# The neighbour network's last layer: one product for both token groups, and the halves put in place by VectorE

## The diff under test

The last layer reads both halves of H2 as one array of 64 columns per neighbour, and takes both token groups at once, with all six columns of the weight: 15 products of 64x6 in place of 60 of 32x3. The result lies in 64 partitions, six values per neighbour, the two groups side by side. VectorE adds the bias in two operations of 64 partitions each; the second one moves the second group's values to partitions 64 to 127. So that the partitions of all that follows agree, the middle two of the four token groups change places in the products before (`at`) and in the loads of the distances.

```diff
-    m_.V, ... = ev("mix_V", ["cl", "z", "mx", "xy", "rc", "nw", "wt"]), ...
+    m_.V, ... = ev("mix_V", ["cl", "za", "z", "mx", "xy", "rc", "nw", "wt"]), ...
...
-                        at = 64 * (q // 2) + 2 * k + q % 2
+                        at = 64 * (q % 2) + 2 * k + q // 2
...
-            hv = [p_.H2[p].rearrange("p (c k) -> p c k", k=16) for p in range(2)]
+            hv = PT[:, 1024:2048].rearrange("p (c k) -> p c k", k=16)
             for k in range(15):
                 if k % 4 == 0:
                     yield
                     w.wait_ge(*m_.A.at("k1", c))
-                for p in range(2):
-                    for q in range(2):
-                        rows = slice(64 * p + 32 * q, 64 * p + 32 * q + 32)
-                        x = e.matmul(pb[rows, 3 * k:3 * k + 3], hv[p][:, :, k], wcm[:, 3 * q:3 * q + 3], start=True, stop=True)
+                x = e.matmul(pb[0:64, 6 * k:6 * k + 6], hv[:, :, k], wcm[:, :], start=True, stop=True)
...
-            b3 = pb[:, 0:45].rearrange("p (k j) -> p k j", j=3)
+            bq = pb[0:64, 0:90].rearrange("p (k q j) -> p k q j", q=2, j=3)
+            bc3 = bcm[:, :].unsqueeze(1).to_broadcast([128, 15, 3])
             yield
             w.wait_ge(*m_.P.at("z", c))
             w.wait_ge(*m_.A.at("ex", c - 1))
+            e.tensor_tensor(z3[0:64], bq[:, :, 0, :], bc3[0:64], ALU.add).then_inc(*m_.V("za"))
             if i:
-                e.tensor_tensor(z3, b3, bcm[:, :].unsqueeze(1).to_broadcast([128, 15, 3]), ALU.add).then_inc(*m_.V("z"))
+                e.tensor_tensor(z3[64:128], bq[:, :, 1, :], bc3[64:128], ALU.add).then_inc(*m_.V("z"))
...
-                at = 128 * i + 64 * (q // 2)
+                at = 128 * i + 64 * (q % 2)
                 e.dma_start(p_.lb[32 * q + 16:32 * q + 17, :].rearrange("a (c k) -> a c k", k=16),
-                            dscr[at:at + 64, :].rearrange("(c u) k -> u c k", u=2)[q % 2:q % 2 + 1]).then_inc(*p_.rel("rel"))
+                            dscr[at:at + 64, :].rearrange("(c u) k -> u c k", u=2)[q // 2:q // 2 + 1]).then_inc(*p_.rel("rel"))
```

More of the change, by code:

```diff
@@ L432, in _program @@
     m_.X = ev("mix_X", ["x"])
-    m_.V, m_.V0 = ev("mix_V", ["cl", "z", "mx", "xy", "rc", "nw", "wt"]), ev("mix_V0", ["z"])
+    m_.V, m_.V0 = ev("mix_V", ["cl", "za", "z", "mx", "xy", "rc", "nw", "wt"]), ev("mix_V0", ["z"])
     m_.G = ev("mix_G", ["ux", "uy", "u4"])
@@ L1226, in mix @@
             w.wait_ge(*m_.A.at("ex", c - 1))
+            e.tensor_tensor(z3[0:64], bq[:, :, 0, :], bc3[0:64], ALU.add).then_inc(*m_.V("za"))
             if i:
-                e.tensor_tensor(z3, b3, bcm[:, :].unsqueeze(1).to_broadcast([128, 15, 3]), ALU.add).then_inc(*m_.V("z"))
+                e.tensor_tensor(z3[64:128], bq[:, :, 1, :], bc3[64:128], ALU.add).then_inc(*m_.V("z"))
             else:
-                e.tensor_tensor(z3, b3, bcm[:, :].unsqueeze(1).to_broadcast([128, 15, 3]), ALU.add).then_inc(*m_.V0("z"))
+                e.tensor_tensor(z3[64:128], bq[:, :, 1, :], bc3[64:128], ALU.add).then_inc(*m_.V0("z"))
                 w.wait_ge(*PV.at("ns", 0))
+                w.wait_ge(*m_.V.at("za", c))
                 w.wait_ge(*m_.V0.at("z", c // NT))
```

## The computation

```
h = gelu(rel @ W1 + b1)          # 17 -> 64, per token and neighbour
h = gelu(h @ W2 + b2)            # 64 -> 64
coord = tanh(h @ Wc + bc)        # 64 -> 2
logit = h @ Wm + bm              # 64 -> 1, then a softmax over the neighbours
```

## Where the time went without the edit

| what | value |
|---|---|
| time, median of 3 runs | 1378.53 us (1375.97 to 1386.25) |
| profiled execution's own time | 1381.84 us |
| its span | 1379.9 us |
| granted TensorE clock, mean | 0.931 |
| PE matmul busy | 1229.8 us (89%), 18497 instructions |
| PE weight load busy | 799.7 us (58%) |
| VectorE busy | 1002.5 us (73%) |
| ScalarE busy | 819.7 us (59%) |
| GpSimd busy | 910.9 us (66%) |

### Its profile

The page is one execution under the profiler, slowest core; times in us unless marked ns, Lnnn a source line. Parts: engine busy times, 40 slices in busy tenths (PEclk is TensorE's granted clock), DMA queues, the critical chain, the costliest instruction groups (busy, mean ns, idle before and its releaser), DMA issues. The chain is left out here.

```text
span 1379.9 us, 47049 instructions
## 1 busy us (share of the span) xinstructions
PE 1229.8 (89%) x18497; PEld 799.7 (58%) x18497; DVE 1002.5 (73%) x4442; ACT 819.7 (59%) x2193; POOL 910.9 (66%) x1321
## 2 busy tenths in 40 slices
PE   6778788898999998999889999998999999999896
PEld 3334454565666665656556565755656565757654
DVE  4877888878777778797686877978888775464432
ACT  3332253557576666668475656767584657666754
POOL 5454777787867677787685676776857476674541
PEclk8686788999999999999999999999999999999998
DMA  6000101101010000000010010100001010101000
GB/s 177 2 1 7 33 10 29 26 16 28 10 30 10 23 17 16 20 18 22 8 29 8 14 25 7 29 8 23 15 7 33 10 35 12 33 16 31 4 2 8
DMA packets 27256, 29.35 MB, mean 21 GB/s; under 512 B 12142, under 2 KB 22287, under 8 KB 27026
## 3 DMA queue, kind: packets, MB, share of 16 engines
q0 software_dynamic: 8336, 16.73, 4.7%
q1 hardware_dynamic: 18690, 9.51, 2.6%
HBM read 24.91 MB, written 2.29 MB: 20 GB/s over the span
## 5 line engine op out<-in xcount | busy, mean ns | idle before, releaser
L1883 POOL DMA_INDIRECT sb<-table,sb x240 | 241.7, 1007 | 82.3 <-issue 51.4
L1041 DVE TENSOR_TENSOR_SCAN ps<-ps,sb 128x47 f32<-128x47 f32 (+3 forms) x1024 | 271.0, 265 | 29.8 <-ACT sb L1455 1.5
L1033 DVE TENSOR_TENSOR ps<-sb,ps 128x24 f32<-128x24 f32 (+3 forms) x1024 | 193.2, 189 | 14.7
L542 PE MATMUL ps<-sb 128*128 128x512 bf16 x585 | 179.5, 418 | 7.7 <-ACT sb L1668 3.2
L1743 POOL TENSOR_TENSOR sb<-sb 128x1 f32<-128x1 f32 x128 | 73.1, 573 | 133.0 <-DVE sb L976 132.3
L610 PE MATMUL ps<-sb 32*32 32x32 f32 x2032 | 69.8, 208 | 38.3 <-DVE sb L1013 37.4
L610 PEld LDWEIGHTS ps<-sb 32*32 32x32 f32 x2032 | 40.9, 108 | 108.6 <-DVE sb L1013 70.8
L621 PEld LDWEIGHTS ps<-sb 32*32 32x32 f32 x2032 | 40.9, 107 | 93.2 <-DVE sb L1049 52.7
L982 DVE TENSOR_TENSOR sb<-ps,sb 128x128 f32<-128x128 f32 x112 | 32.1, 288 | 79.5 <-PE ps L708 25.6
L542 PEld LDWEIGHTS ps<-sb 128*128 128x128 bf16 x585 | 55.3, 106 | 59.6 <-issue 16.5
L1379 ACT ACTIVATE sb<-ps 128x128 f32<-128x128 f32 x128 | 35.1, 276 | 86.8 <-PE ps L565 86.4
(11 more groups left out here) (316 smaller groups left out, 3506.3 us busy)
## 6 DMA issues: line engine op xcount, KB each, us to landing
sb<-table,sb POOLq DMA_INDIRECT x240
sb<-in_cs SPq DMA_DIRECT2D x16, 128.0 KB
table<-sb SPq DMA_DIRECT2D x17, 64.0 KB, 1.5
sb<-dscr SPq DMA_DIRECT2D x64, 2.0 KB
out<-sb SPq DMA_DIRECT2D x16, 64.0 KB
sb<-in_x SPq DMA_DIRECT2D x3, 256.0 KB, 5.4
sb<-in_wex SPq DMA_DIRECT2D x1, 512.0 KB, 4.1
sb<-in_rvx SPq DMA_DIRECT2D x1, 512.0 KB, 3.9
```

What stands on the lines that cost most here:

```text
L542: e.matmul(b[:, 0:512], onesb[:, :], onesb[:, :].unsqueeze(1).to_broadcast([128, 4, 128]), start=True, stop=True)
L1033: e.tensor_tensor(at(psP, p + ROW - 3 - 2 * m, [ROW, 3], [2, m], [1, 2]), AC[:, row(n, k), :, HIST - 2 * m:HIST].rearrange("p r (a b) -> p ...
L1041: e.tensor_tensor_scan(at(psD, 16 + k + COMB * skip, [COMB, 3 * ROW - skip]), at(psP, p + skip, [1, 3 * ROW - skip]), Q[:, i % 32, skip:3 ...
L1883: e.indirect_dma_start(GA[:, k, :], None, table[0:128 * i + 128, :] if i else table0, bass.IndirectOffsetOnAxis(u[:, k:k + 1], 0)).then_in ...
```

## Timing with the edit

Slower: a run takes 1.6% more time than it did.

The changed kernel took 1410.01 us (median of 10 runs, 1399.54 to 1414.37) against 1385.39 us for the one before (10 runs): the ratio is 1.0165, 95% interval 1.0124 to 1.0206. It is slower, by some 23 to 25 us.

A forecast was written before the change was run, and what follows sets the result against it. PE was taken as nearly the whole limit; about 15 us of PE work removed, two thirds counted as 10 us, less 1 us for VectorE: 1378.5 - 9 = 1369.5 us, range 1358 to 1382.

The forecast's parts named there:

- 35 to 45 ns for a record: Last layer's 30 added 64-column records a tile: estimated between 70 ns (128 columns) and 17 ns (32), 1.05 to 1.35 us a tile.
- what was removed: Last layer's 1920 matmul records, 60 products a tile: 34.7 us of PE, 2.17 us a tile, 17 ns a record.
- the expected gain: PE in the last layer: 0.8 to 1.1 us won a tile, 13 to 18 us in 16 tiles.
- PE's time decides here: Where the change acts, PE is nearly the whole limit: busy 271 to 279 us of each 300 us, in fixed order.
- The rule that two thirds of PE's time count: PE idles 7 to 10% on other engines, so about 15 us of removed PE work counts as 10 us.
- One more addition per tile of 0.2 us: VectorE between products and tanh: 16 times 0.2 us is 3.3 us of work, charged as 1 us of time.
- The other side that was named: Last layer's 30 records don't overlap, 100 ns each, 3 us a tile: 1394 us; slower by over 1% had chance 0.08.

## Review

### Why the prediction was wrong

The prediction was 1369.5 us in a range of 1358 to 1382 us, with a chance of 0.08 for slower by over 1%. The kernel took 1410.01 us where the one before took 1385.39, 24.6 us more.

**The main cause: 64 strided columns, loaded in one place.** In the changed kernel the last layer has 15 products per tile, in float32, two records each; the weight is 64 values per partition that lie 16 values (64 bytes) apart in H2. A record takes 115 to 120 ns, the products' line in the profile 59.1 us of PE where the 60 small products took 36.9 us. With adjacent values in place of the strided ones and nothing else changed (the outputs are then not the network's), a record took 63 ns, the line 36.2 us and the kernel 1382.28 us, as much as the kernel before (1383.39 us beside it). The 60 small products read with the same stride, but they lay in four column groups of the array and their loads ran beside each other: with only 32 strided columns loaded, all in one place, a record took 61 ns; four groups in turn came every 17 ns, about 61 / 4. The change read each value once and not twice, half the columns in all, but put one place where there were four at once: per neighbour and record pass, 115 ns against 4 times 17 = 68 ns. When the 15 products alternated between two column halves, still strided, a record took 61 ns and the kernel 1381.42 us. Removing either the stride or the single place removes the loss.

The Trainium skill states both halves. "SBUF — State Buffer", section "Specifications (TRN2)", says that SBUF is read in lines of 16 bytes and that full bandwidth needs at least two hits in a line; the stride here puts one value in each, and the runs agree at full clock, 115 against 61 to 63 ns. "TensorEngine Tiling (Array Packing)", section "Key Properties", says that different tiles can load weights and multiply in parallel; the runs agree, 61 against 115 ns for the same strided weights.

**The step that failed: 35 to 45 ns for a record.** I priced it as half of a 128-column record, read as 70 ns from one pair of records at 797.86 us in the timeline of before. That distance held one weight load and not two: the pair's first load had started 0.21 us ahead of its product, beside the product of another line (first line below). The same line of the program elsewhere in that trace, its loads and its products, and the group behind it:

```profile
797.65 0.41 PEld L857 LDWEIGHTS ps<-sb 128*128 128x128 f32 x2
...
554.46 0.30 PEld L857 LDWEIGHTS ps<-sb 128*128 128x128 f32 x2
...
554.46 0.39 PE L857 MATMUL ps<-sb 128*128 128x8 f32 x2
554.70 0.47 PE L861 MATMUL ps<-sb 128*128 128x128 f32 x2
```

Here the first load starts with its product, and two records take 0.24 us, 120 ns each; 17 of the 32 pairs of this line in that trace are like this one, and 4 are at 70 to 81 ns. Half of 120 ns is 60 ns, what adjacent 64 columns measured. Even this would have said 30 records times 60 ns = 1.8 us a tile, against 2.0 us (120 records times 17 ns) or the 2.31 us that follow: a gain of 4 to 8 us of PE. And it would still have missed the stride, which was in the code (`hv[:, :, k]` with k the innermost of 16); the 128-column row that I scaled has none. I took 64 strided columns at 35 to 45 ns where they cost 115 to 120, and 1.05 to 1.35 us a tile where the line takes 59.1 / 16 = 3.7 us.

**A smaller misreading: what was removed.** The 34.7 us that I took for the 60 products of all tiles were summed from 200 us on and leave out the first tile. The line takes 36.9 us, 2.31 us a tile and not 2.17. This made the expected gain too small, by 2 us, and had no part in the miss. VectorE is busy 80 to 81% in the middle, not 79%.

**Right: PE's time decides here.** With the 60 products put back and VectorE's two additions kept, the kernel is back at 1385.54 us. The rule that two thirds of PE's time count was not tested by itself, as the clock moved along with the line. Added PE time came with more than its own length: from the adjacent products once to the strided ones the line grew by 22.9 us and the kernel by 27.7 us (1410.01 against 1382.28, of different sets of runs; 25 us by the ratios to the kernel before); issuing the adjacent ones twice added 38.0 us to the line and 43.3 us to the kernel. In both longer kernels the granted clock was lower, and that is in these numbers (last paragraph of this part). Saved PE time gave back about 0.6: loading 32 adjacent columns in place of 64 took 14.8 us off the line and 8.6 us off the kernel, as PE then waits for others.

**Not contradicted: VectorE.** One more addition per tile of 0.2 us was predicted at 1 us of time. With the products put back the ratio was 1.0017 (0.9982 to 1.0051), between nothing and 7 us. With the adjacent weights, where VectorE does all that it does in the changed kernel and the products' line takes 36.2 us, it was 0.9983 (0.9957 to 1.0008), 1 us more than before at most.

**The other side that was named** had records that don't overlap, at 100 ns each, and 1394 us. It was the right form with too low a price: it put the cause in missing overlap alone and charged only the line's own time. It got 0.08 because one row of 70 ns seemed to rule it out; like rows elsewhere in the trace would have shown 120 ns.

**What the line doesn't hold.** The span grew by 24.1 us (1404.0 against 1379.9): PE's line by 22.2 us, PE's other work by 13.5 us ((1265.5 - 59.1) - (1229.8 - 36.9)), less 11.6 us of idle time that was filled (150.1 to 138.5). The 13.5 us go with a lower granted clock, 0.931 before and 0.917 after. In the trace of the changed kernel the clock falls in the stretch in which the line runs (874.70 to 879.15 us in this tile):

```profile
855.00:874.00 19.00, 17.96 (x181) 9.59 (x179) 16.37 (x60) 12.57 (x35) 12.38 (x21) 1.00 0.02 5
874.00:882.00 8.00, 7.71 (x81) 6.36 (x78) 6.52 (x34) 5.64 (x12) 4.86 (x8) 0.66 0.13 33
882.00:900.00 18.00, 17.82 (x253) 13.18 (x249) 16.01 (x83) 15.64 (x44) 14.67 (x19) 0.96 0.13 32
```

The kernel before has the same fall in the same tile (0.64 from 862 to 869 us), but not in every tile. With clock levels of 1.2 and 2.4 GHz, 0.931 is 190 us at the lower one (2 x 0.069 x 1379.9) and 0.917 is 233 us.

The lower clock is no chance of one profile. It was 0.910 to 0.920 in all 12 executions of the changed kernel and 0.919 to 0.938 in 40 of the one before (medians 0.9145, and 0.930 to 0.933). It goes with the length of the products' line and not with the stride: issuing the adjacent products twice (74.2 us) had 0.906 to 0.916, while every kernel with a line of 21 to 37 us had medians of 0.93 to 0.94, the strided products in alternating halves too. What it costs can only be estimated: of the kernel before, an execution at 0.938 took 1373.36 us and one at 0.921 took 1388.38 us, 9 us for 0.01, so 0.0155 less would be some 14 of the 24.6 us, with the line's own length the rest. Within the changed kernel and within the others the same slope is 3 to 14 us for 0.01, so the split is rough. Why a longer line lowers the clock is not shown.

### What to carry to other kernels

Fewer products are no cheaper by themselves: in this kernel, with 3 to 8 moving columns, the price of a float32 product was its weight load, by its columns, by whether they are adjacent, and by how many column groups load beside each other. Before four small products become one wide one, multiply both out as loads: columns times the price of a strided or adjacent column, divided by the places in which they run at once. And take a price from the whole set of like rows, with the same stride, never from one pair in a timeline: where another product ran just ahead of the pair, its first load may already have been made.

### What the runs showed of the hardware

- Float32 weight loads that pace their products, in one place of the array: 64 strided columns 115 to 120 ns a record, 64 adjacent 61 to 64, 32 strided 61, 32 adjacent 36, 128 adjacent 120 (line 857 before). At full clock a stride of 64 bytes costs a factor of 1.7 to 1.9.
- At half the granted clock adjacent 64-column records take 110 ns in place of 61, while the strided ones are no slower than at full clock. In the changed kernel eight of them took 0.98 us (122 ns each) at half clock and 0.97 us (121 ns) at full clock:

```profile
563.96 1.05 PE L785 MATMUL ps<-sb 128*64 128x6 f32 x8
564.94 0.61 PE L868 MATMUL ps<-sb 128*128 128x128 bf16 x4
...
959.47 1.04 PE L785 MATMUL ps<-sb 128*64 128x6 f32 x8
960.44 0.49 PE L858 MATMUL ps<-sb 128*128 128x128 f32 x2
```

```profile
core 0: us, PE busy (x) PEld busy (x) DVE busy (x) ACT busy (x) POOL busy (x), PEclk, DMA share, GB/s
564.00:564.90 0.90, 0.90 (x9) 0.90 (x8) 0.90 (x5) 0.00 (x0) 0.00 (x0) 0.50 0.00 0
959.50:960.40 0.90, 0.90 (x9) 0.90 (x8) 0.20 (x2) 0.90 (x4) 0.78 (x1) 1.00 0.30 73
```

  So the stride's price is one of the full clock; in stretches at half clock adjacent values gain next to nothing.
- The profile's busy time of the line (59.1 us) and the time that it holds PE (the sum of 116 to 125 ns per record over 480 records, 56 to 60 us) agree here; with overlapping records the mean of one (255 ns, 204 ns before) says nothing of the pace. The distance from a group's start to the next group's does, if the group is long: a pair's can miss a load that was made ahead (70 against 120 ns).
